# Earlier loads of X and earlier zeros of the expert slots in a gated cross-attention and expert kernel

## Chip, cores and metric

One core of one Trainium2 chip. The metric is the device time of one execution, in microseconds (us), as the median of several runs.

## What is computed

```python
x = x + jnp.tanh(g_xattn[0]) * xattn(_layernorm(x), ctx, ctx, mask, w_q, w_k, w_v, w_o)   # x 8x256x128, ctx 8x1601x128
x = x + jnp.tanh(g_ffn[0]) * ffn(_layernorm(x), Wg, bg, W1, W2, W3)
# xattn, 16 heads of 8
scores = jnp.einsum('bhqd,bhkd->bhqk', Q, K) / jnp.sqrt(jnp.float32(dk))
scores = jnp.where(mask == 0, NEG, scores)
out = jnp.einsum('bhqk,bhkd->bhqd', jax.nn.softmax(scores, axis=-1), V)
...
# ffn: 8 experts, the best 2 of each token, 320 slots an expert
buf = jnp.zeros((E * capacity + 1, d), xt.dtype).at[flat_idx.reshape(-1)].set(src)
h = jax.nn.silu(jnp.einsum('ecd,edh->ech', disp, W1)) * jnp.einsum('ecd,edh->ech', disp, W2)
out = jnp.einsum('ech,ehd->ecd', h, W3)
```

## The kernel before

X stays in SBUF, two tiles of 128 tokens a batch. The kernel picks one of two paths by the mask; the one that runs here takes the last 400 keys of each batch. K and Q are split into three bf16 parts, written to DRAM (kspread, qspread) and read back in stacked form (KSa, QS), in three sets used in turn. Row maxima of the scores are found first (TensorE L1216, VectorE L1682), turned into mT and copied by DMA into rows of QS in two halves a batch; the scores with the maximum taken off are then formed (L1266) and go through Exp on ScalarE (L977). In batch b of the main loop the engines form the exponentials of batch b, the maxima of batch b+1, K and Q of batch b+2, and the statistics of X of batch b+3 (VectorE, at step 7 of 16), each engine in the order of its own program. SyncE issues nearly all transfers in the order of its program; ScalarE's queue carries the zeros of the DRAM tensor slots (2,560 rows of 132 floats) and the first maximum rows. After the last batch the rows of the slots are gathered for the experts.

Of the kernel before, what the change touches and what calls it, by code (L numbers as in the profile page):

```python
# [35 lines left out]
P = 128  # L36
# [3 lines left out]
QT = S // P  # L40
# [9 lines left out]
E, HID, CAP = 8, 512, 320  # L50
# [3 lines left out]
ROW = D + 4  # L54
# [45 lines left out]
def flamingo_kernel(nc, x, ctx, mask, g_xattn, g_ffn, w_q, w_k, w_v, w_o, w_g, b_g, w1, w2, w3, out):  # L100
    slots = nc.dram_tensor("slots", [E * CAP, ROW], F32, kind="Internal").ap()
# [3 lines left out]
    x_tiles = x.rearrange("b (q p) d -> p b q d", p=P)  # L105
    out_tiles = out.rearrange("b (q p) d -> p b q d", p=P)

    with ExitStack() as stack:
# [3 lines left out]
        def sem(name):  # L112
            return stack.enter_context(nc.semaphore(name))
# [6 lines left out]
        zrow = sb("zrow", [P, ROW], F32)  # L120
# [18 lines left out]
        X = sb("X", [P, NTT, D], F32)  # L139
# [98 lines left out]

        s_w = [sem("w_k_loaded"), sem("w_q_loaded"), sem("w_v_and_w_o_loaded")]
        s_mask = [sem("mask_window_loaded"), sem("mask_rest_loaded")]  # L240
        s_x = [sem(f"x_loaded{i}") for i in range(4)]
        s_ctx = [sem("ctx_loaded0"), sem("ctx_loaded1")]
        s_expw = sem("expert_weights_loaded")
        s_zero = sem("slots_zeroed")
        s_pre = sem("pool_setup")
        s_vpre = sem("vector_setup")
# [42 lines left out]
        s_qs = [sem(f"q_stack_written{i}") for i in range(NSET)]  # L289
# [10 lines left out]
        s_mr = sem("max_rows_written")  # L300
# [125 lines left out]
        def _(eng):  # L426
# [15 lines left out]

            def load_rest_of_x():

                eng.dma_start(X[:, 6:, :].rearrange("p (b q) d -> p b q d", q=QT), x_tiles[:, 3:]).then_inc(s_x[3], 16)

            def spread_k(path, b, i):

# [102 lines left out]
            with eng.If(fast == 1):  # L551

                def bias_rows(st):
                    eng.wait_ge(s_fillp, 2 * st)
                    for row in (MASK_ROW, STRIP + MASK_ROW):
                        eng.dma_start(KSp[st][row:row + 1, :, 0:KEYS],
                                      keybias[:, :].unsqueeze(1).broadcast_to([1, PAIRS, KEYS])).then_inc(s_bias[st], 16)

                bias_rows(1)
                spread_k(padded, 1, 0)  # L560
                load_ctx(padded, 2, 0)
                spread_q(padded, 1)
                stack_k(padded, 1, 0)
                stack_q(padded, 1)
                eng.dma_start(X[:, 4:6, :], x_tiles[:, 2]).then_inc(s_x[2], 16)
                for b in range(B):
                    if b == 0:
                        max_rows(padded, b, 1)
                    if b + 2 < B:
                        spread_k(padded, b + 2, 0)  # L570
                    if b >= 1:
                        max_rows(padded, b, 1)
                    if b == 0:
                        bias_rows(2)
                        load_rest_of_x()
                    if b + 3 < B:
                        load_ctx(padded, b + 3, 0)
                    if b + 2 < B:
                        stack_k(padded, b + 2, 0)
                        spread_q(padded, b + 2)  # L580
                        stack_q(padded, b + 2)
                    if b + 1 < B:
                        max_rows(padded, b + 1, 0)
                    expert_weights(b)
                    if b >= 1:
                        store_x2(b - 1)
                store_x2(B - 1)
            with eng.Else():
                eng.dma_start(X[:, 4:6, :], x_tiles[:, 2]).then_inc(s_x[2], 16)
                load_rest_of_x()  # L590

                quarter = (SK + 3) // 4
                quarters = KSa[:, :].rearrange("p (s k) -> p s k", k=quarter)
                eng.wait_ge(s_rowpat, 1)
                eng.wait_ge(s_fillp, 2)
                eng.wait_ge(s_const, 32)
                eng.wait_ge(s_ks0, 32)
                eng.wait_ge(s_qs0, 32)
                for row in (MASK_ROW, STRIP + MASK_ROW):
                    eng.dma_start(quarters[row:row + 1], zero_row[:, 0:quarter].unsqueeze(1)  # L600
                                  .broadcast_to([1, 4 * PAIRS, quarter])).then_inc(s_const2, 16)

                eng.wait_ge(s_ctxT_ps, 1)
                for n in range(2):
                    eng.wait_ge(s_ctx[n], 32)
                with eng.Fori(0, B) as b:
                    load_ctx(general, b, 0)
                    load_ctx(general, b, 1)
                    for i in range(NWIN):
                        spread_k(general, b, i)  # L610
                        stack_k(general, b, i)
                        if i + 2 < NWIN:
                            load_ctx(general, b, i + 2)
                    spread_q(general, b)
                    stack_q(general, b)
                    for half in range(2):
                        max_rows(general, b, half)
                    store_x2(b)
                    end_of_batch(eng, b)
                for e in range(E):  # L620
                    expert_weights(e)
# [279 lines left out]
        def _(eng):  # L901
# [117 lines left out]
            eng.wait_ge(s_flag, 1)  # L1019
            fast = eng.value_load(flag[0:1, 0:1], min_val=0, max_val=1)  # L1020
            with eng.If(fast == 1):
                copy_ctxT(padded, 1, 0)
                high_k(padded, 1, 0)
                copy_xnT(padded, 1)
                high_q(padded, 1)
                copy_mT(padded, 0, 0)
                eng.wait_ge(s_mT, 1)
                for hp in range(2):
                    row, src = STRIP * hp + MAX_ROW, 3 * HH // 2 * hp
                    eng.dma_start(QS[row:row + 3, 0, 0:PAIRS // 2, :], mT[src:src + 3 * HH // 2, 0, :]).then_inc(s_mr, 16)  # L1030
                copy_v(padded, 1, 0)
                copy_ctxT(padded, 2, 0)
                for b in range(B):
                    ahead, last = b + 2 < B, b == B - 1
                    for h in range(H):

                        if h == 1 and ahead:
                            high_k(padded, b + 2, 0)
                        if h == 2 and ahead:
                            scale_x(b + 2)  # L1040
                        if h == 3:
                            copy_mT(padded, b, 1)
                        if h == 3 and b >= 2:
                            exp_gap(b - 2)
                        if h == 5 and b == 1:
                            eng.wait_ge(s_vpre, 1)
                            eng.dma_start(slots.rearrange("(p r) n -> p r n", p=P),
                                          zrow[:, :].unsqueeze(1).broadcast_to([P, E * CAP // P, ROW])).then_inc(s_zero, 16)
                        if h == 4 and ahead:
                            copy_xnT(padded, b + 2)  # L1050
                        if h == 4 and b >= 1:
                            copy_o(padded, b - 1, 1)
                        if h == 8 and b >= 1:
                            copy_oc(b - 1)
                        if h == 6 and ahead:
                            high_q(padded, b + 2)
                        if h == 11 and ahead:
                            copy_v(padded, b + 2, 0)
                        if h == 12 and b + 1 < B:
                            copy_mT(padded, b + 1, 0)  # L1060
                        if h == 12:
                            copy_o(padded, b, 0)
                        if h == (11 if last else 13) and b >= 1:
                            copy_xn2T(b - 1)
                        if h == 14 and last:
                            exp_gap(b - 1)
                        if h == 15 and b + 3 < B:
                            copy_ctxT(padded, b + 3, 0)
                        exp(padded, b, h // 4, h % 4)
                copy_o(padded, B - 1, 1)  # L1070
                copy_oc(B - 1)
                copy_xn2T(B - 1)
                exp_gap(B - 1)
# [538 lines left out]
        def _(eng):  # L1612
# [6 lines left out]
            def moments(path, b):  # L1619

                n = path.batch(b)
                wait(eng, s_rs, 4 * n)
                if not path.general:
                    eng.wait_ge(s_x[min(b, 3)], 16)
                c, xb = ln.at(n), x_pair(b)
                for q in range(QT):
                    c.also(eng.bn_stats(bn[:, q, :], xb[:, q, :]))
# [276 lines left out]
            with eng.Else():  # L1904
# [9 lines left out]
                        ins.then_inc(s_gbq, 1)  # L1914
                gb.next(ins)
                eng.wait_ge(s_gbq, 1)
                for n in range(4):
                    eng.wait_ge(s_x[n], 16)
                with eng.Fori(0, B) as b:
                    moments(general, b)  # L1920
# [58 lines left out]
```

## Time and profile before

| | us |
|---|---|
| median of 3 runs (lowest to highest) | 355.89 (354.64 to 355.96) |
| the profiled execution | 356.51 |
| its span | 354.8 |
| TensorE busy | 306.0 (86%) |
| VectorE busy | 213.1 (60%) |
| ScalarE busy | 168.9 (48%) |
| GpSimd busy | 160.7 (45%) |

A busy share is over the whole span, which holds a setup (to about 52 us), the main loop over eight batches and the experts, each with another limit. The mean granted TensorE clock was 0.971 of full speed. The profile's page slices the span into 40 parts of 8.87 us; TensorE's busy tenths and the DMA engines' busy tenths are

```profile
PE   3588999599499999999999998988979899999970
...
DMA  4852843943973564764754660043000602222221
```

The lowest digits of TensorE inside the main loop are in the slices from 62.1 us (5) and from 88.7 us (4).

### The profile page before, as it was taken

The numbers are of one execution on the slowest core, as the hardware profiler recorded it, in microseconds if no ns is written. First come the engines' busy times: TensorE is split into PE (matmuls) and PEld (weight loads), VectorE is DVE, ScalarE is ACT, GpSimd is POOL, SyncE is SP. The second block draws the span as 40 slices with busy tenths as digits, with TensorE's granted clock in tenths as the row PEclk, the third lists the DMA queues.
The fourth block names the chain that finished last, engine by engine and source line by source line (L and its number), as shares of the span: only waits on it lengthen the run. The fifth ranks groups of instructions, "written<-read, shape, count | busy, mean of one in ns | idle before, by whom it ended". The sixth has DMA issues, their size and how long they took to land.

```text
span 354.8 us, 6998 instructions
## 1 busy us (share of the span) xinstructions
PE 306.0 (86%) x2367; PEld 150.8 (43%) x2367; DVE 213.1 (60%) x609; ACT 168.9 (48%) x313; POOL 160.7 (45%) x348
## 2 busy tenths in 40 slices
PE   3588999599499999999999998988979899999970
PEld 1323333143144344443443433333434477777750
DVE  3558766477478988988989899952331233232210
ACT  2202137278256767667677666776500233333330
POOL 4323744303322356455364461451655065565563
PEclk9999999699879999999999999999999999999996
DMA  4852843943973564764754660043000602222221
GB/s 105 285 130 63 149 60 87 199 133 101 164 146 108 127 129 137 160 129 153 152 143 117 114 174 4 5 119 106 9 21 11 157 9 20 22 25 19 22 19 12
DMA packets 51916, 34.07 MB, mean 96 GB/s; under 512 B 4394, under 2 KB 49264, under 8 KB 51872
## 3 DMA queue, kind: packets, MB, share of 16 engines
q1 hardware_dynamic: 44002, 29.35, 35.0%
q0 software_dynamic: 3968, 2.53, 5.3%
q10 hardware_dynamic: 3902, 1.66, 3.4%
q8 instruction: 21, 0.34, 0.4%
q14 instruction: 23, 0.19, 0.2%
HBM read 20.31 MB, written 13.93 MB: 97 GB/s over the span
## 4 chain that ended last, share of the span: by engine, by line
PE 43%; DVE 23%; issue 12%; DMA 9%; POOL 6%; ACT 2%; SPq 2%; POOLq 1%; ACTq 0%; DVEq 0%
DVE wmax L1682 12%; PE ps_t L1580 9%; PE ps_o L1305 6%; PE ps_s L1593 4%; PE ps_t L1266 3%; DMA X<-in_x_dram 3%; PE ps_s L1408 3%; DMA QS<-mT 3%; PE ps_s L1216 3%; DMA probs<-slots 2%; PE ps_o L1593 2%; PE ps_m L1183 2%; POOL slots L777 2%; PE ps_t L1233 1%; PE ps_m L1346 1%
## 5 line engine op out<-in xcount | busy, mean ns | idle before, releaser
L977 ACT ACTIVATE probs<-ps_t 128x768 f32<-128x768 f32 (+1 forms) x128 | 106.6, 837 | 69.2 <-PE ps_t L1266 43.2
L1682 DVE TENSOR_REDUCE wmax<-ps_s 128x1 f32<-128x400 f32 x224 | 116.8, 566 | 19.8 <-PE ps_s L1216 19.5
L1266 PE MATMUL ps_t<-QS,KSa 64*128 64x256 bf16 x384 | 73.5, 280 | 4.7 <-DMA QS<-mT 4.7
L1216 PE MATMUL ps_s<-KSa,QS 61*128 61x400 bf16 x224 | 64.7, 345 | 9.1 <-DVE wmax L1682 5.2
L1305 PE MATMUL ps_o<-probs,VSf 128*32 128x256 f32 x768 | 62.9, 399 | 2.5 <-ACT OT L985 1.6
L1266 PEld LDWEIGHTS ps_t<-QS,KSa 64*128 64x128 bf16 x384 | 28.1, 95 | 54.5 <-issue 30.6
L895 POOL DMA_INDIRECT out_dram<-probs,slot_to x24 | 36.4, 1517 | 24.9 <-ACT probs L1128 18.9
L1950 DVE TENSOR_TENSOR probs<-ps_t,probs 128x320 f32<-128x320 f32 x32 | 15.7, 492 | 43.8 <-ACT probs L1118 43.8
L777 POOL DMA_INDIRECT slots<-rows,slot_i x32 | 32.5, 1014 | 14.3 <-issue 7.0
L1118 ACT ACTIVATE probs<-ps_t 128x320 f32<-128x320 f32 x32 | 14.0, 438 | 26.6 <-PE ps_t L1580 26.6
L1216 PEld LDWEIGHTS ps_s<-KSa,QS 61*128 61x128 bf16 x224 | 17.3, 94 | 21.9 <-DVE wmax L1682 20.1
L1580 PE MATMUL ps_t<-dispT,W1S 128*128 128x320 f32 x64 | 24.2, 459 | 0.6 <-DVE dispT L1941 0.6
L1305 PEld LDWEIGHTS ps_o<-probs,VSf 128*32 128x32 f32 x768 | 16.9, 109 | 18.1 <-issue 13.8
L1580 PE MATMUL ps_t<-dispT,W2S 128*128 128x320 f32 x64 | 22.5, 432 | 0.0
L724 POOL TENSOR_SCALAR mrest<-wmax 128x16 f32<-128x16 f32 x16 | 4.3, 266 | 37.7 <-issue 17.1
L1688 DVE TENSOR_REDUCE wmax<-ps_t 128x2 f32<-128x800 f32 x16 | 15.6, 990 | 6.9 <-PE ps_t L1233 6.8
L1403 PE MATMUL ps_t<-onesb,identb 128*128 128x512 bf16 x83 | 19.4, 379 | 0.0
L1593 PEld LDWEIGHTS ps_s<-W3S,probs 128*128 128x128 f32 x128 | 16.4, 191 | 4.4 <-DVE probs L1950 2.5
L1593 PE MATMUL ps_s<-W3S,probs 128*128 128x128 f32 x128 | 17.0, 277 | 1.1 <-DVE probs L1950 1.1
L1408 PE MATMUL ps_s<-onesb,identb 128*128 128x512 bf16 x56 | 15.1, 382 | 0.8 <-issue 0.8
L1580 PEld LDWEIGHTS ps_t<-dispT,W2S 128*128 128x128 f32 x64 | 12.2, 190 | 5.1
L735 POOL TENSOR_SCALAR vareps<-mv 128x2 f32<-128x2 f32 x8 | 1.8, 225 | 27.4 <-DVE mv L1737 27.4
(198 smaller groups left out, 427.6 us busy)
## 6 DMA issues: line engine op xcount, KB each, us to landing
KSa<-kspread SPq DMA_DIRECT2D x14, 300.0 KB, 5.8
QS<-qspread SPq DMA_DIRECT2D x14, 192.0 KB, 3.6
kspread<-kparts SPq DMA_DIRECT2D x8, 300.0 KB, 3.4
W1S<-in_L_ffn_W_dram SPq DMA_DIRECT2D x8, 256.0 KB
W2S<-in_L_ffn_W_dram SPq DMA_DIRECT2D x8, 256.0 KB
W3S<-in_L_ffn_W_dram SPq DMA_DIRECT2D x8, 256.0 KB
kspread<-kparts SPq DMA_DIRECT2D x8, 200.0 KB, 4.3
C<-in_ctx_dram SPq DMA_DIRECT2D x8, 192.0 KB, 3.7
```

What stands on the lines that cost most here:

```text
L777: eng.indirect_dma_start(slots[:, :], bass.IndirectOffsetOnAxis(ap=slot_i[:, p, q, k:k + 1], axis=0), row[:, q, :], None, bounds_check=E * ...
L895: eng.indirect_dma_start(out_rows, bass.IndirectOffsetOnAxis(ap=slot_to[0:n, e, k:k + 1], axis=0), orow[0:n, e % 2, k, :], None, bounds_ch ...
L977: eng.activation(probs[0:rows, (4 * r + j) % 8, 0:cols], ps_t[(4 * r + j) % 2][0:rows, 0:cols], ACT.Exp, scale=SCALE).then_inc(s_ex, 1)
L1216: eng.matmul(ps_s[k % 2][:, 0:path.keys], QS[r:r + MAX_ROW, path.set_of(b), h // 2, P * q:P * (q + 1)], path.ks(b, i)[r:r + MAX_ROW, h // ...
L1266: ins = eng.matmul(dst[:, S * t:S * (t + 1)], path.ks(b, i)[row:row + SROWS, h // 2, KT * t:KT * (t + 1)], QS[row:row + SROWS, st, h // 2, ...
L1305: ins = eng.matmul(ps_o[VCOL * j:VCOL * (j + 1), out], path.vs(b, i, t)[:, VCOL * h:VCOL * (h + 1)], probs[:, (4 * r + j) % 8, S * t:S * ( ...
L1403: eng.matmul(ps_t[0][:, 0:512], identb[:, :], onesb[:, 0:1].broadcast_to([P, 512]), start=True, stop=True)
L1408: eng.matmul(ps_s[0][:, 0:512], identb[:, :], onesb[:, 0:1].broadcast_to([P, 512]), start=True, stop=True)
L1580: ins = eng.matmul(ps_t[n % 2][:, 512 * g:512 * g + CAP], w[:, e, P * k:P * (k + 1)], dispT[:, e % 2, :], start=True, stop=True)
L1593: ins = eng.matmul(ps_out[c][0:n, 0:D], hT[e % 2][:, k, c0:c0 + n], W3S[:, e, k, :], start=(k == 0), stop=(k == HK - 1))
L1682: eng.tensor_reduce(wmax[:, b % 2, k % 2, h:h + 1], ps_s[k % 2][:, 0:KEYS], AX.X, ALU.max)\
L1950: eng.tensor_tensor(hT[e % 2][:, k, :], ps_t[n % 2][:, 512:512 + CAP], silu[:, n % 2, :], ALU.mult)\
```

## The change

SyncE loads X of batches 2 and 3 behind the second stacks (batch 1's), each with its own semaphore, and not batch 2's alone. The remaining X (now batches 4 to 7) and the bias rows of set 2 are issued before the main loop, once the first maximum rows have landed, and not behind the K of batch 2. ScalarE issues the zeros of the slots before the main loop, after the first Q stack has landed, and not at step 5 of batch 1. The semaphores' counts follow.

```diff
@@ SyncE @@
-                eng.dma_start(X[:, 6:, :].rearrange("p (b q) d -> p b q d", q=QT), x_tiles[:, 3:]).then_inc(s_x[3], 16)
+                eng.dma_start(X[:, 8:, :].rearrange("p (b q) d -> p b q d", q=QT), x_tiles[:, 4:]).then_inc(s_x[4], 16)
...
                 stack_k(padded, 1, 0)
                 stack_q(padded, 1)
-                eng.dma_start(X[:, 4:6, :], x_tiles[:, 2]).then_inc(s_x[2], 16)
+                for n in (2, 3):
+                    eng.dma_start(X[:, 2 * n:2 * n + 2, :], x_tiles[:, n]).then_inc(s_x[n], 16)
+                eng.wait_ge(s_mr, 32)
+                bias_rows(2)
+                load_rest_of_x()
                 for b in range(B):
                     if b == 0:
                         max_rows(padded, b, 1)
...
-                    if b == 0:
-                        bias_rows(2)
-                        load_rest_of_x()
@@ ScalarE @@
             with eng.If(fast == 1):
+                eng.wait_ge(s_vpre, 1)
+                eng.wait_ge(s_qs[0], 32)
+                eng.dma_start(slots.rearrange("(p r) n -> p r n", p=P),
+                              zrow[:, :].unsqueeze(1).broadcast_to([P, E * CAP // P, ROW])).then_inc(s_zero, 16)
                 copy_ctxT(padded, 1, 0)
...
-                        if h == 5 and b == 1:
-                            eng.wait_ge(s_vpre, 1)
-                            eng.dma_start(slots.rearrange("(p r) n -> p r n", p=P),
-                                          zrow[:, :].unsqueeze(1).broadcast_to([P, E * CAP // P, ROW])).then_inc(s_zero, 16)
@@ VectorE @@
-                    eng.wait_ge(s_x[min(b, 3)], 16)
+                    eng.wait_ge(s_x[min(b, 4)], 16)
```

## Rows read from the trace of the kernel before

**Rows 1.** The chain that ended last: start us, us, what.

```profile
52.11 0.57 DVE krest L1654
...
59.87 5.15 DMA X<-in_x_dram
...
87.02 9.58 DMA QS<-mT
...
113.91 0.57 DVE krest L1654
...
138.86 0.57 DVE krest L1654
```

**Rows 2.** Busy time by stretch: us from the span's start, engines' busy us.

```profile
core 0: us, PE busy (x) PEld busy (x) DVE busy (x) ACT busy (x) POOL busy (x), PEclk, DMA share, GB/s
...
28.00:32.00 4.00, 3.18 (x12) 0.75 (x11) 3.48 (x8) 0.74 (x3) 2.44 (x7) 1.00 0.00 0
...
40.00:44.00 4.00, 4.00 (x22) 1.88 (x20) 2.97 (x3) 0.54 (x2) 3.94 (x7) 1.00 0.95 148
```

**Rows 3.** DMA queues of the page: packets, MB, share of 16 engines' span.

```profile
q10 hardware_dynamic: 3902, 1.66, 3.4%
```

More of the change, by code:

```diff
@@ L240, in flamingo_kernel @@
         s_mask = [sem("mask_window_loaded"), sem("mask_rest_loaded")]
-        s_x = [sem(f"x_loaded{i}") for i in range(4)]
+        s_x = [sem(f"x_loaded{i}") for i in range(5)]
         s_ctx = [sem("ctx_loaded0"), sem("ctx_loaded1")]
@@ L588, in _ @@
             with eng.Else():
-                eng.dma_start(X[:, 4:6, :], x_tiles[:, 2]).then_inc(s_x[2], 16)
+                for n in (2, 3):
+                    eng.dma_start(X[:, 2 * n:2 * n + 2, :], x_tiles[:, n]).then_inc(s_x[n], 16)
                 load_rest_of_x()
@@ L1916, in _ @@
                 eng.wait_ge(s_gbq, 1)
-                for n in range(4):
+                for n in range(5):
                     eng.wait_ge(s_x[n], 16)
```

## The prediction

> TensorE is busy in 86% of the span, but the change acts on two places early in the main loop where it stands still for data. The chain of waits passes through the load of the remaining X for 5.15 us and through the copy of the row maxima into QS for 9.58 us [rows 1]. Steps of that chain that recur once a batch, the rest of K, stand at 52.11, 113.91 and 138.86 us: the first two batches of the main loop took 61.80 us, the next one alone 24.95. Two batches at the later pace would take 49.90, so 11.9 us is the room, the slow clock behind both gaps included [rows 1].
>
> The first gap is batch 3's X, which was a part of one load of five batches, issued at 59.87. It now leaves with batch 2's X, near 42 us, and should be there long before the statistics ask for it. The second gap I put down to the slots' zeros, issued from ScalarE's queue at that point. They are 1.35 MB of that queue's 1.66 MB, and the queue took 3.4% of 354.8 us, so about 9.8 us of all 16 engines [rows 3]. The copy of the maxima waited behind them. Issued near 27 us, they start while the DMA engines are idle (share 0.00 and 0 GB/s from 28 to 32 us) [rows 2].
>
> They don't fit there entirely. Some 4 to 5 us of them run into batch 1's K and Q stacks, issued from 33 us on, and the share was 0.95 from 40 to 44 [rows 2]. X of batch 3 adds another 128 KB. The stacks are first needed at about 52 us, so I charge 0 to 4 us for a late start of the main loop, likeliest 1.5. The larger load of X ahead of the second maximum rows of batch 0 should cost nothing, or a few tenths. Sum: 355.9 - 11.9 + 1.9 = 345.9 us.
>
> The strongest way to the other side: the zeros delay each dependent transfer of batch 1 (K written, K stacked, Q stacked) by several us in turn, and the wait for X comes back at the head of the loop, in all some 12 us or more, which ends at 358 us.
>
> I predict 346.0 us, with a range of 342.5 to 351.0. Chances: faster by over 0.5% 0.92, within 0.5% 0.04, slower by over 0.5% 0.04.

## The result and the profile after

The kernel after took 342.83 us (median of 4 runs, 342.06 to 343.46) against 355.92 us before (354.64 to 357.15). The ratio is 0.9632 with a 95% interval of 0.9592 to 0.9671, so it is 3.7% faster. The profiled execution took 342.76 us, its span 341.0, at a mean granted clock of 0.989.

The page of the kernel after: busy time of the engines, the span in 40 slices of 8.53 us, and ScalarE's queue (packets, MB, share of 16 engines).

```profile
PE 301.2 (88%) x2367; PEld 149.6 (44%) x2367; DVE 212.4 (62%) x609; ACT 168.5 (49%) x313; POOL 160.3 (47%) x348
...
PE   2588999999999999999999989998979999999960
...
DMA  3877863755736547446546520430001512222221
...
q10 hardware_dynamic: 3902, 1.66, 2.3%
```

The two low digits of TensorE in the main loop are gone. ScalarE's queue carried the same 1.66 MB in 2.3% of the span instead of 3.4% [rows 3].

The chain of the kernel after, at the steps that answer to those of before (start us, us, what):

```profile
52.02 0.57 DVE krest L1656
...
75.62 0.57 DVE krest L1656
...
100.57 0.58 DVE krest L1656
```

The main loop starts where it did (52.02 against 52.11 us), and its first two batches take 48.55 us instead of 61.80 [rows 1]. The step between them stands at 82.12 us in the kernel before, in its timeline of VectorE:

```profile
82.12 0.57 DVE L1654 TENSOR_TENSOR krest<-ps_m,kparts 128x400 f32<-128x400 f32 x1 [0.97 <-ACT kparts L923]
```

So batch 0 went from 30.01 to 23.60 us (6.41 less) and batch 1 from 31.79 to 24.95 (6.84 less). Together that is 13.25 us of the 13.8 by which the span of the profiled execution fell (354.8 to 341.0); the medians differ by 13.1. Batch 2 takes 24.95 us before and 24.96 after.

The waits of the kernel before from 50 to 113.91 us that a DMA ended (who waited, for what: us in total, times, longest):

```profile
PEld ps_t L1266 <- DMA QS<-mT: 5.1, 1, 5.1
PE ps_t L1266 <- DMA QS<-mT: 4.7, 1, 4.7
DVE bn L1627 <- DMA X<-in_x_dram: 4.7, 1, 4.7
```

After, from 50 to 130 us, the wait for X is gone, and of those for the maxima a wait of 0.4 us of the weight load is left. What surrounds each gap of before is seen in the busy time by stretch (columns as in rows 2):

```profile
60.00:65.00 5.00, 1.59 (x12) 0.60 (x8) 0.45 (x1) 1.21 (x2) 1.24 (x2) 0.95 0.77 198
65.00:70.00 5.00, 3.88 (x29) 1.05 (x29) 3.68 (x10) 1.83 (x2) 2.68 (x10) 0.50 1.05 180
...
92.00:96.00 4.00, 0.00 (x0) 0.00 (x0) 0.44 (x3) 0.09 (x1) 1.29 (x6) 0.90 1.29 137
96.00:100.00 4.00, 3.36 (x25) 1.53 (x26) 1.90 (x4) 1.50 (x2) 0.00 (x0) 0.50 1.16 208
```

and in the same stretches after:

```profile
60.00:65.00 5.00, 4.75 (x46) 1.99 (x47) 4.73 (x13) 3.25 (x5) 3.69 (x12) 1.00 0.58 122
65.00:70.00 5.00, 4.62 (x49) 1.93 (x47) 3.34 (x9) 3.80 (x8) 0.14 (x1) 1.00 0.69 130
...
92.00:96.00 4.00, 3.55 (x35) 1.56 (x35) 3.49 (x11) 2.81 (x6) 0.27 (x1) 1.00 0.76 172
96.00:100.00 4.00, 4.00 (x37) 1.99 (x39) 3.18 (x16) 2.70 (x5) 1.24 (x6) 1.00 0.50 156
```

Behind each gap the granted clock was 0.50 for one stretch. The chains show what that cost behind the second gap. Before:

```profile
97.82 0.85 PE ps_o L1305 x8
...
102.26 1.11 PE ps_m L1183 x8
```

and the same groups after:

```profile
86.40 0.43 PE ps_o L1307 x8
...
88.92 1.11 PE ps_m L1185 x8
```

Eight matmuls into ps_o took 0.85 us instead of 0.43, and from them to the group of L1183 (L1185 after) it was 4.44 us instead of 2.52. From there to the next krest both kernels took 11.65 us. Each gap thus cost its wait of 4.7 us and about 2 us more (6.41 and 6.84 in all). Behind the second gap 1.9 of those 2.1 us lie in this one piece at the slow clock.

The zeros stand at another place, with another time to landing. Their issue in the timelines of before and of after:

```profile
86.55 0.62 ACTq L1047 DMA_DIRECT2D slots<-zrow  x1
```

```profile
25.09 0.62 ACTq L1026 DMA_DIRECT2D slots<-zrow  x1
```

and the DMA views of before and of after (KB each, us from issue to landing):

```profile
slots<-zrow ACTq DMA_DIRECT2D x1, 1320.0 KB, 12.6
```

```profile
slots<-zrow ACTq DMA_DIRECT2D x1, 1320.0 KB, 8.5
```

### The profile page after: what moved, and what is told of

It reads as the page before. It is cut to its first block, busy times and chain, and to the rows that moved or that the text cites. A ratio compares the mean times of both kernels' runs of the same rounds, so it can differ in the third digit from the quotient of the medians.

```text
span 341.0 us, 7001 instructions
## 1 busy us (share of the span) xinstructions
PE 301.2 (88%) x2367; PEld 149.6 (44%) x2367; DVE 212.4 (62%) x609; ACT 168.5 (49%) x313; POOL 160.3 (47%) x348
## 3 DMA queue, kind: packets, MB, share of 16 engines
q10 hardware_dynamic: 3902, 1.66, 2.3%
## 4 chain that ended last, share of the span: by engine, by line
PE 48%; DVE 27%; issue 10%; POOL 7%; ACT 3%; DMA 2%; POOLq 1%; SPq 0%; DVEq 0%; ACTq 0%
DVE wmax L1684 14%; PE ps_t L1582 10%; PE ps_o L1307 6%; PE ps_t L1405 4%; PE ps_s L1595 4%; PE ps_t L1268 3%; PE ps_s L1410 3%; PE ps_s L1218 3%; POOL slots L779 2%; PE ps_o L1595 2%; DMA X<-in_x_dram 2%; PE ps_m L1185 2%; PE ps_t L1235 1%; DVE krest L1656 1%; DVE O L1717 1%
## 5 line engine op out<-in xcount | busy, mean ns | idle before, releaser
L1268 PE MATMUL ps_t<-QS,KSa 64*128 64x256 bf16 x384 | 72.0, 274 | 0.0
L1218 PE MATMUL ps_s<-KSa,QS 61*128 61x400 bf16 x224 | 63.1, 336 | 4.9 <-DVE wmax L1684 0.8
L1307 PE MATMUL ps_o<-probs,VSf 128*32 128x256 f32 x768 | 61.1, 389 | 2.5 <-ACT OT L987 1.6
L1307 PEld LDWEIGHTS ps_o<-probs,VSf 128*32 128x32 f32 x768 | 16.7, 108 | 17.7 <-issue 13.3
L710 POOL CAST qparts<-qrest 128x256 bf16<-128x256 f32 x7 | 2.8, 396 | 21.6 <-DVE qrest L1662 12.6
```

The source lines that it names most:

```text
L1218: eng.matmul(ps_s[k % 2][:, 0:path.keys], QS[r:r + MAX_ROW, path.set_of(b), h // 2, P * q:P * (q + 1)], path.ks(b, i)[r:r + MAX_ROW, h // ...
L1268: ins = eng.matmul(dst[:, S * t:S * (t + 1)], path.ks(b, i)[row:row + SROWS, h // 2, KT * t:KT * (t + 1)], QS[row:row + SROWS, st, h // 2, ...
L1307: ins = eng.matmul(ps_o[VCOL * j:VCOL * (j + 1), out], path.vs(b, i, t)[:, VCOL * h:VCOL * (h + 1)], probs[:, (4 * r + j) % 8, S * t:S * ( ...
```

## Experiments

The four kernels ran on one chip and share the runs of the kernel before there: 356.48 us (7 runs, 355.3 to 359.96). Where batches are given, they run from one krest to the next in the profiled execution.

### The loads of X alone

```diff
 (from the kernel after)
-                eng.wait_ge(s_vpre, 1)
-                eng.wait_ge(s_qs[0], 32)
-                eng.dma_start(slots...)             # ahead of the main loop
...
+                        if h == 5 and b == 1:
+                            eng.wait_ge(s_vpre, 1)
+                            eng.dma_start(slots...)
```

> The loads of X and the bias rows as in the kernel after, the slots' zeros back at step 5 of batch 1 of the main loop. Theory (two separate gaps, one for each part of the change): only the first gap goes. In the two traces batch 0 of the main loop, from one step krest to the next, went from 30.01 to 23.60 us and batch 1 from 31.79 to 24.95. So batch 0 should take about 23.6 us, batch 1 still about 31.8 with a wait for the copy of the maxima of some 4.7 us, and the kernel 355.9 - 6.4 = 349.5 us. Rival (the second gap was a follow-on of the first, which had pushed SyncE's transfers together): batch 1 takes about 25 us although the zeros are issued in it, and the kernel about 343.

Measured: 348.21 us (347.22 to 349.69), ratio 0.9744 (0.9673 to 0.9814). Batch 0 took 23.89 us, batch 1 28.76. The first gap went, as the theory says. The rival falls, since the zeros still cost 3.8 us in batch 1 against 24.95. But they cost less than the 6.8 us that were expected, and what waits is another step. The chain of this kernel:

```profile
80.40 0.76 SPq L502
...
81.21 0.70 SPq L502
...
87.73 9.55 DMA qspread<-qparts
...
98.18 0.74 SPq L502
...
98.96 2.72 DMA QS<-mT
...
101.73 0.39 PE ps_t L1268
```

The zeros were issued at 80.84 us. The second maximum rows of batch 1 (L502, issued at 80.40 and 81.21) went out at the same moment. They cost TensorE next to nothing, for its weight load waited 0.47 us for them:

```profile
86.29 0.09 PEld L1268 LDWEIGHTS ps_t<-QS,KSa 64*128 64x128 bf16 x1 [0.47 <-DMA QS<-mT]
```

Instead the writes of batch 3's Q took 9.55 us. SyncE waits for them before it issues the Q stack and then the first maximum rows of batch 2, and for those TensorE waited 2.5 us, until 101.7.

### The zeros alone

```diff
 (from the kernel before)
+                eng.wait_ge(s_vpre, 1)
+                eng.wait_ge(s_qs[0], 32)
+                eng.dma_start(slots...)             # ahead of the main loop
                 copy_ctxT(padded, 1, 0)
...
-                        if h == 5 and b == 1:
-                            eng.wait_ge(s_vpre, 1)
-                            eng.dma_start(slots...)
```

> The kernel before with the slots' zeros alone moved ahead of the main loop. Theory of two separate gaps: batch 0 keeps its wait for X (about 4.7 us on VectorE) and takes about 30.0 us, batch 1 takes about 25.0, the kernel 355.9 - 6.8 = 349.1 us. The rival, by which the first gap brings about the second: batch 1 still takes clearly more than 25 us, and the time stays above 353.

Measured: 350.01 us (349.04 to 350.74), ratio 0.9802 (0.973 to 0.9873). Batch 0 took 30.63 us with a wait of VectorE for X of 5.0 us, batch 1 took 24.94. The theory of two separate gaps holds and the rival falls: the wait for X was there, and no wait for a copy of the maxima followed it. The step krest of the third batch stands at 107.45 us, 6.46 earlier than before.

```profile
82.51 0.57 DVE L1654 TENSOR_TENSOR krest<-ps_m,kparts 128x400 f32<-128x400 f32 x1 [0.97 <-ACT kparts L923]
107.45 0.57 DVE L1654 TENSOR_TENSOR krest<-ps_m,kparts 128x400 f32<-128x400 f32 x1
```

### The remaining X back in the loop

```diff
 (from the kernel after)
-                eng.wait_ge(s_mr, 32)
-                bias_rows(2)
-                load_rest_of_x()
                 for b in range(B):
...
+                    if b == 0:
+                        bias_rows(2)
+                        load_rest_of_x()
```

> The kernel after with the bias rows of set 2 and the load of batches 4 to 7 of X back behind the K of batch 2 in the main loop; batch 3's X still loaded early. Theory (the first gap was nothing but batch 3's X in the late load): no wait of VectorE for X, batch 0 about 23.6 us, the kernel within 0.5 us of 342.8. Rival (the rest's 512 KB, issued among the transfers of the loop, costs time by itself, so that the new place of the rest carries part of the gain): batch 0 over 24.5 us, the kernel 344.5 us or more.

Measured: 344.69 us (342.96 to 345.29), ratio 0.9638 (0.9566 to 0.971). The profiled execution took 345.29 us; batch 0 took 25.33 us, batch 1 25.78. Batch 3's X on its own removed the wait of VectorE, so the first gap was that load. The theory's figures (batch 0 near 23.6 us, the kernel within 0.5 us of 342.8) were missed, and those of the rival (over 24.5 us, and 344.5 or more) came. The new place of the rest saves 2.56 us in the two batches of the profiled executions (51.11 against 48.55), but the ratios of the two kernels to the kernel before (0.9638 and 0.9632) do not part them, so its size stays open. How it acts is seen in the chain of this kernel:

```profile
63.88 6.25 DMA qspread<-qparts
...
71.02 0.78 SPq L502
...
71.85 2.58 DMA QS<-mT
...
74.47 0.28 PE ps_t L1268
```

The 512 KB, issued at 59.71 us, stand ahead of batch 2's K stack and Q writes; the first maximum rows of batch 1 leave at 71.02 instead of 69.45 us, and TensorE waits 1.4 us for them.

### The maximum rows ahead of the K of batch 3

```diff
 (from the kernel with the loads of X alone)
-                    if b == 0:
+                    if b <= 1:
                         max_rows(padded, b, 1)
                     if b + 2 < B:
                         spread_k(padded, b + 2, 0)
-                    if b >= 1:
+                    if b >= 2:
                         max_rows(padded, b, 1)
```

> The kernel with X as after and the zeros in batch 1 of the loop, and here SyncE issues the second maximum rows of batch 1 ahead of the K of batch 3 (three writes of 600 KB in all) and not behind it. Theory (the copy of the maxima is 12 KB that stands in its queue behind 600 KB, while the zeros on the other queue take half of the DMA engines): the copy lands before or just as the zeros begin, no wait of TensorE for it, batch 1 about 25 us and the kernel 343 us with the zeros still in the loop. Rival (the zeros alone hold the copy up, whatever stands ahead of it, as the wait for all 16 engines ends with their queue): the wait stays at 3 us or more, batch 1 at 30 us or more, the kernel near 349.

Measured: 351.58 us (350.27 to 352.8), ratio 0.9859 (0.9784 to 0.9934). Batch 0 took 24.06 us, batch 1 31.96. The theory's forecast of 343 us is missed. The rival's number comes closer, but its mechanism is not what the chain shows:

```profile
78.59 0.73 SPq L502
...
81.58 10.55 DMA kspread<-kparts
92.15 0.33 SPq L472
...
94.08 5.44 DMA qspread<-qparts
...
100.42 0.77 SPq L502
101.23 2.71 DMA QS<-mT
103.94 0.05 issue
103.99 0.39 PE ps_t L1268
```

The second maximum rows of batch 1 left at 78.59 us, before the zeros (79.91), and nothing waited long for them. The writes of batch 3's K now came after the zeros and took 10.55 us, and everything that SyncE issues behind them moved with them: K stack, Q writes, Q stack, and the first maximum rows of batch 2 at 100.42 us instead of 98.18. TensorE waited 5.7 us for those. So in these two orders of SyncE's queue the zeros held up another transfer each time, and the wait for the maxima came back either way.

## Why the direction came out as forecast, and where the steps behind the size missed

**Main cause.** The change took away two gaps early in the main loop, in which TensorE, VectorE and ScalarE stood nearly still. Each was a wait for data of 4.7 us with about 2 us behind it, mostly while TensorE ran at half clock. One was VectorE's wait for batch 3's X, which was part of a late load of five batches. The other was TensorE's wait for a copy of the row maxima, held up by 1,320 KB of zeros from ScalarE's queue. Batches 0 and 1 (each from one krest of VectorE to the next, in the profiled execution) went from 61.80 to 48.55 us, 13.25 less, and the kernel from 355.92 to 342.83, 13.1 less. With the loads of X moved alone it took 348.21 us, with the zeros moved alone 350.01, each against 356.48 on the same chip.

**Two gaps, two causes: right.** The prediction put the first gap down to batch 3's X and the second to the zeros. With the zeros moved alone, the wait for X stayed (5.0 us, batch 0 at 30.63 us) and the wait for the maxima went (batch 1 at 24.94 us). With the loads of X moved alone, batch 0 took 23.89 us, and the zeros still cost batch 1 3.8 us.

**The room of 11.9 us: too small by 1.35.** The prediction took the pace of the third batch, 24.95 us, for both of the first two. That held for batch 1 (24.95) but not for batch 0, which takes 23.60 us once nothing holds it up. By the program no earlier batch's output, second normalisation or routing runs in it, and in the kernel after the engines had less to do there than in batch 1 (columns as in the tables of stretches: TensorE, its weight loads, VectorE, ScalarE, GpSimd):

```profile
52.02:75.62 23.60, 22.44 (x205) 8.91 (x202) 18.57 (x44) 17.02 (x28) 8.45 (x26) 1.00 0.56 132
75.62:100.57 24.95, 23.46 (x229) 10.36 (x225) 21.63 (x63) 17.78 (x31) 8.21 (x24) 1.00 0.55 129
```

The room was 61.80 - 23.60 - 24.95 = 13.25 us.

**The charge of 1.9 us for a late start of the loop and tenths more: wrong, it was nothing.** The prediction had the zeros start near 27 us, work for 9.8 us and run 4 to 5 us into the K and Q transfers of batch 1 from 33 us on (its own figures give 3.8), and charged 1.5 us for that. They were issued at 25.09 us and had landed 8.5 us later, at 33.6, while the first of those transfers was issued at 32.79. The overlap was under 1 us, and the loop began at 52.02 us instead of 52.11. In the two other kernels that issue the zeros there, they landed after 9.3 us, the overlap was under 2 us, and the loop began at 51.88 and 51.96. For the same reason nothing came of the 12 us that the prediction feared on the other side, from zeros that delay each transfer of batch 1 in turn. The 9.8 us came from ScalarE's queue at 3.4% of the span, but that time was itself stretched by traffic: with the zeros in a nearly empty stretch, the same queue's 1.66 MB took 2.3%. A duration read in a crowded stretch was used as the price in an empty one.

These two misses, 1.35 and 1.9 us, go the same way and account for the 3.1 us between the sum of 345.9 and the 342.8 measured, which is only 0.3 us inside the lower end of the predicted range (342.5).

**The larger load of X ahead of the second maximum rows should cost nothing: right, and perhaps it gains.** In the kernel after, the 512 KB of the remaining X were issued at 49.04 us and landed 3.8 us later, before the second maximum rows of batch 0 were issued at 55.12, and nothing waited long for those. With the remaining X and the bias rows put back into the loop, and batch 3's X still early, the first two batches took 51.11 us instead of 48.55 in the profiled executions, since those 512 KB then stand ahead of batch 2's stacks and so of a copy of the maxima, for which TensorE waited 1.4 us. The timed ratios (0.9638 and 0.9632) do not resolve that part, so how much of the 13.1 us it holds is open.

**"The copy of the maxima waited behind the zeros": right for this kernel, but narrower than the mechanism.** With the zeros in the loop, what SyncE issued within their 12 to 13 us was slow. Before the change that was the copy of the maxima (9.58 us for 6 KB). With X alone moved, it was the Q writes (9.55 us), and the wait moved to the next batch's maxima. With X alone moved and the maximum rows issued ahead of the K writes, it was the K writes (10.55 us), and the kernel took 351.58 us, no better than the 348.21 without that step. SyncE issues in the order of its program and stops before each stack of K or Q until its writes have landed, so a delay of these writes reaches the maxima behind them. The DMA view of the kernel with X alone moved, from 74 to 103 us, shows the crowd:

```profile
slots<-zrow ACTq DMA_DIRECT2D x1, 1320.0 KB, 11.6
KSa<-kspread SPq DMA_DIRECT2D x2, 300.0 KB, 11.0
...
qspread<-qparts SPq DMA_DIRECT2D x1, 192.0 KB, 9.5
```

and the kernel with the remaining X back in the loop, whose zeros are early, in the same stretch:

```profile
KSa<-kspread SPq DMA_DIRECT2D x2, 300.0 KB, 5.4
...
qspread<-qparts SPq DMA_DIRECT2D x1, 192.0 KB, 3.9
```

The Trainium skill, page "DMA: Bandwidth & Descriptors", section "Queues, rings and completion order", states that each DMA engine takes turns between the queues it has work for, packet by packet. By that rule a second queue is no separate road: the trace agrees, as transfers of SyncE's queue took 9.5 and 11.0 us beside ScalarE's zeros and 3.9 and 5.4 without.

**The two gains do not simply add.** In the profiled executions, X alone took 9.15 us off the first two batches (61.80 to 52.65), the zeros alone 6.23 (61.80 to 55.57), both 13.25 and not 15.4. In the loop the zeros cost 61.80 - 55.57 = 6.23 us while X came late, and 52.65 - 48.55 = 4.10 once it came early. In the first case they were issued at 86.55 us, and the copy of the maxima at their side took 9.58 us. In the second they were issued at 80.84 us, the copy issued at 81.21 let TensorE go on at 86.3, and the zeros reached TensorE only through a longer chain. Why the same 6 KB took 9.58 us in one place and 5 in the other is open.

**The clock behind a gap: right to count it in.** After TensorE had done 1.59 us of work in 5, the granted clock was 0.50 from 65 to 70 us; after 4 us without work it was 0.50 from 96 to 100, which is the lower of its two levels, 1.2 GHz of 2.4. The Trainium skill, page "TensorE: Matmul & The Clock Gate", section "Part 1: The HAM clock gate (the "warmup" mystery)", states those two levels and that an idle engine falls to the lower; the trace agrees. The prediction had this in its room without a term of its own, because it compared whole batches and not waits.

## What to carry to other kernels

Price a gap by comparing whole iterations, and check that the iteration you compare with does the same work; the first ones of a pipeline do less. A bulk transfer with a late deadline belongs where the DMA engines are idle, and neither a queue of its own nor another order of the other queue kept it out of the way of a chain of dependent transfers here. Split a load whose first part is needed early, and take the duration of a transfer from a stretch as crowded as the one it moves to.

## What the runs showed that was not expected

- A small transfer beside a bulk one can take several times as long: 6 KB of maxima took 9.58 us and three Q writes of 64 to 192 KB 9.1 to 9.6 us, beside zeros that landed after 12.6 and 11.6 us. The Q writes landed at 97.3 us, some 5 us behind the zeros, so the K stack in their own queue (11.0 us) had a part in it that no run separates. Away from the zeros, a copy of the maxima took 2.6 to 3.0 us in the chains.
- The zeros themselves landed 8.5 us after issue in the quiet stretch, 9.3 in the two other kernels that issue them ahead of the loop, and 11.6 to 13.3 in the loop.
- With 512 KB of X issued at 59.7 us and not at 49.0, SyncE's chain came late enough for TensorE to wait 1.4 us, and the mean granted clock was 0.66 from 75 to 80 us, though nothing waited for that X itself.
